# Other slots and paired products in a software-pipelined attention and feed-forward kernel

## The chip, the cores and the metric

One core of one Trainium2 chip runs the whole program. The metric is device time in microseconds (us) from the start of the program to its end, the median of three runs. A profile of one more execution gives what each engine did: TensorE (PE, with PEld for its weight loads), VectorE (DVE), ScalarE (ACT), GpSimd (POOL) and SyncE (SP), which issues all the DMAs.

## The reference

A pre-norm transformer block over 16 sequences of 512 tokens, model width 256, all in float32:

```
x = x + attn(layernorm(x))
x = x + ffn(layernorm(x))

attn: c_q = h W_DQ + b, c_kv = h W_DKV + b            # 32 wide each
      q = [c_q W_UQ + b , c_q W_QR + b]               # 8 heads of 128 + 32
      k = [c_kv W_UK + b, h W_KR + b (one for all heads)]
      v = c_kv W_UV + b
      softmax(q k^T / sqrt(160)) v, heads joined, W_O + b_O
ffn:  Wq = clip(round(W / (mean|W| + 1e-5)), -1, 1)   # for W1 and W2
      relu(x Wq1^T + b1) Wq2^T + b2                   # 256 -> 1024 -> 256
```

## The kernel before

**Folded weights.** Since c_q and c_kv are only 32 wide, W_UQ, W_UK and W_QR are folded once into a small matrix A (held as A1 and a rounding remainder A2), and W_UV with W_O into M. A head's scores then need a contraction over 106 rows: the keys KS (three blocks of 32 rows that hold high and low parts, two rows with a bias row and its remainder, eight one-hot rows that select a head's maximum) against the queries CQS. The values V are 32 wide, so the product of four heads' weights with V fills the 128 output partitions of one bank, 32 for each head; TensorE does that as a group of column-tiled matmuls. Matmuls marked fp32r take one pass of high and one of low parts where exactness is wanted.

**Steps and slots.** The batch is software-pipelined. Step s (from -2 to 17) works on four sequences at once: it prepares the input, queries and keys of sequence s+2, takes the row maxima of s+1, computes scores, exponentials and products of s, and the output projection and feed-forward layers of s-1 and s-2. Steps 2 to 13 are complete and run in a hardware loop, two per turn. Each step has 32 slots. In slot n TensorE issues, in this order:
- the score pass ST(n) (L898, bank n % 2), whose exponential ScalarE writes to E (L542);
- a task of TASKS_A, if there is one: X0 and X1 transpose the normalised input, K projects it, G0, G1 and GB make the keys of heads 0 to 3, of heads 4 to 7 and the bias row, V the values, R turns the maxima. All write the single bank GA;
- the maximum pass MX(n + LEAD) (L910, two banks), whose row maximum VectorE takes (L694). Pass m waits for the maximum of pass m - 2;
- a task of TASKS_F: O0, O1 output projection, T0, T1 transposes of the second normalised input, H0 to H7 first feed-forward layer, Y0 to Y3 second. All write the single bank GF, each waits until the one before has been read;
- at n = 0 and 16 the `sums` (row sums of four heads, 16 column-tiled matmul instructions in two groups of eight, L872 and L874) and, at n = 1, 5, 9, ..., one `product` (eight instructions, L883).

Every engine runs the same slots in its own order: V_AT gives (slot, 0 = ahead of the slot's maximum or 1 = behind it) for VectorE's tasks, S_AT the slots of ScalarE's normalisations, G_AT those of GpSimd's. In a slot, ScalarE does the exponential first, then the normalisation, then the A task, then the F task. The engines' queues are strictly in order: what stands behind a waiting instruction waits too.

**Chains that come up below.** Normalisation: VectorE takes statistics of xln in two halves ("ln stats a", "ln stats b", the latter with aggregate and variance `vareps`), GpSimd the power -0.5 ("pow"), VectorE `nmr` ("ln nmr"), ScalarE scales ("ln a", "ln b", two tiles each), TensorE transposes (X0). Keys: TensorE, ScalarE (high part), VectorE (low part, which frees GA), then twelve DMAs within SBUF (`keys`) and one from a DRAM buffer, `gscr`, for the bias rows (`key_rows`). Attention normalisation: sums, VectorE LT, rec, back (transpose, reciprocal, transpose), un (product with bank U). First layer: TensorE H, ScalarE relu (L612), VectorE copy to hh (L781), GpSimd subtraction to hl (L449). GpSimd also adds the exponentials of three of four key tiles (`esum`, L469).

**Set-up.** Steps -2 and -1 also fold the weights: `query_weights` in step -2, and `other_weights` in step -1, which makes M and battn, and clips, rounds and transposes W1 and W2 (L647, L649, L857, L524).

Of the kernel before, what the change touches and what calls it, by code (L numbers as in the profile page):

```python
# [5 lines left out]
F32 = mybir.dt.float32  # L6
# [5 lines left out]
P = 128  # L12
# [12 lines left out]
V_AT = {"LT1": (1, 0), "rec1": (1, 1), "H4": (2, 0), "back1": (2, 0), "un1": (2, 1), "G1": (3, 0),  # L25
# [36 lines left out]
def layer_kernel(nc, x, W_DQ, b_DQ, W_UQ, b_UQ, W_DKV, b_DKV, W_UK, b_UK, W_UV, b_UV, W_QR, b_QR, W_KR, b_KR,  # L62
# [22 lines left out]
    with ctx:  # L85
# [14 lines left out]
        ones32 = sb("ones32", [P, 32])  # L100
        neghalf = sb("neghalf", [P, NT])
# [44 lines left out]
        ob = sb("ob", [P, 2, D])  # L146
# [3 lines left out]
        w1n = Ef[:, 0:2048].rearrange("p (n d) -> p n d", n=NF)  # L150
        w2n = Ef[:, 2048:4096].rearrange("p (n f) -> p n f", n=KD)
        wo = Ef[:, 4096:6144].rearrange("p (h n) -> p h n", h=H)
        wuq = Ef[0:DC, 6144:7168]
        wuk = Ef[0:DC, 7168:8192]
        Sf = esum[:, :, :].rearrange("p h s -> p (h s)")
        wuv = Sf[0:DC, 0:1024]
        LQ = Sf[:, 1024:1288].rearrange("p (h c) -> p h c", h=H)
        RK = Sf[:, 1288:1544].rearrange("p (h c) -> p h c", h=H)
        uvT = Sf[:, 1544:1800].rearrange("p (h c) -> p h c", h=H)
        X0f = x2[0][:, :, :].rearrange("p t d -> p (t d)")  # L160
        AF = X0f[:, 0:GCOLS]
# [12 lines left out]
        brow = X1f[0:H, 512:896].rearrange("h (k p) -> h k p", k=3)
        b1row = X1f[0:H, 896:1024]
        wabs = hid[:, :, :].rearrange("p f s -> p (f s)")
        onehot = un[0:H, :, :].rearrange("k g s -> k (g s)").rearrange("k (h p) -> k h p", h=H)

# [7 lines left out]
        TURN = (U, GF, ST[1], ST[0])  # L186
# [5 lines left out]
        w_f1 = sem("w_f1")  # L192
        w_f2 = sem("w_f2")
# [14 lines left out]
        su_pe = sem("su_pe")  # L208
        su_dve = sem("su_dve")
        su_act = sem("su_act")  # L210
# [39 lines left out]
        o_sent = [sem(f"o_sent{i}") for i in range(2)]  # L250
# [7 lines left out]
        N_QK, N_QR, N_K, N_F2, N_O = 4, 2, 8, 3, 4  # L258
# [72 lines left out]
        def _(sp):  # L331
# [19 lines left out]
            at = loads(w_f1)  # L351
            at(w1n, W1.rearrange("(n p) d -> p n d", p=P))
# [4 lines left out]
            at = loads(w_f2)  # L357
            at(w2n, W2.rearrange("(n p) f -> p n f", p=P))
            at(b1row, b1.rearrange("(n p) -> n p", p=P))
            at(b2row[:, :], b2.rearrange("(a n) -> a n", a=1).broadcast_to([P, D]))  # L360
# [4 lines left out]
            at(bot, b_O.rearrange("(a n) -> a n", a=1).broadcast_to([P, D]))  # L365

# [11 lines left out]
            def send(st, t):  # L378
                sp.wait_ge(y_free, (st.s - 2) * NT + t + 1)
                sp.dma_start(out[bass.ds(st.s - 2, 1), t * P:(t + 1) * P, :].rearrange("a p d -> p (a d)"),  # L380
                             ob[:, t % 2, :]).then_inc(o_sent[t % 2], 16)

            def step(st):
# [5 lines left out]
                if st.mx:  # L389
                    p = 1 - st.par  # L390

                    sp.wait_ge(ga_free, a_index(st, "G1") + 1)
                    sp.dma_start(CQS[p][0:3 * DC, :].bitcast(F32), CQX[p][0:3 * DC, :].bitcast(F32)).then_inc(cqs_in, 16)
                    sp.wait_ge(g_sent, (s + 2) * 16)
                    key_rows(p, 1)
                    keys(p, 1)
                if st.ffn:
                    send(st, 0)
                    send(st, 1)
                if st.a:  # L400

                    sp.wait_ge(ga_free, a_index(st, "G0") + 1)
# [617 lines left out]
```

## Time and profile before

| | |
|---|---|
| median of three runs | 1065.94 us (1063.87 to 1066.99) |
| the profiled execution, own time / span | 1064.33 / 1062.1 us |
| TensorE busy | 943.7 us, 89% |
| VectorE, ScalarE, GpSimd busy | 714.9, 545.7, 587.2 us |
| up to the first score pass | 87 us |
| one step of the loop | 60.34 us (from one copy into CQS at 248.22 to the eleventh after it at 911.95) |
| mean granted TensorE clock | 0.979 of full speed |

A granted clock of 1.00 is 2.4 GHz, 0.50 is 1.2 GHz. Matmuls overlap in the array and their ends are modelled, so the distance between two starts tells what one costs, and its duration does not. Idle time of an engine is shown with the instruction whose end released it.

### The profile page before, as it was taken

The numbers are of one execution on the slowest core, as the hardware profiler recorded it, in microseconds if no ns is written. First come the engines' busy times: TensorE is split into PE (matmuls) and PEld (weight loads), VectorE is DVE, ScalarE is ACT, GpSimd is POOL, SyncE is SP. The second block draws the span as 40 slices with busy tenths as digits, with TensorE's granted clock in tenths as the row PEclk, the third lists the DMA queues.
The fourth block names the chain that finished last, engine by engine and source line by source line (L and its number), as shares of the span: only waits on it lengthen the run. The fifth ranks groups of instructions, "written<-read, shape, count | busy, mean of one in ns | idle before, by whom it ended". The sixth has DMA issues, their size and how long they took to land.

```text
span 1062.1 us, 17255 instructions
## 1 busy us (share of the span) xinstructions
PE 943.7 (89%) x5034; PEld 566.4 (53%) x5034; DVE 714.9 (67%) x1361; ACT 545.7 (51%) x966; POOL 587.2 (55%) x450
## 2 busy tenths in 40 slices
PE   4487899899999989899998989999998989999897
PEld 2154344565656555465555555565655646564566
DVE  2366658767677676867677676767777676764364
ACT  2234446555555555646465555555465555646432
POOL 1003535737486674737576573747576473759550
PEclk9988989999999999999999999999999999999998
DMA  7212212112021213112131312202121311110100
GB/s 180 74 43 63 72 38 72 39 44 77 25 78 48 81 38 86 44 34 76 28 82 43 86 38 66 64 25 77 37 82 38 91 38 46 56 47 2 40 14 27
DMA packets 51927, 59.39 MB, mean 56 GB/s; under 512 B 9920, under 2 KB 37376, under 8 KB 51808
## 3 DMA queue, kind: packets, MB, share of 16 engines
q1 hardware_dynamic: 51872, 58.80, 20.4%
q14 instruction: 39, 0.32, 0.1%
q8 instruction: 16, 0.26, 0.1%
HBM read 21.28 MB, written 8.91 MB: 28 GB/s over the span
## 4 chain that ended last, share of the span: by engine, by line
PE 66%; DVE 16%; issue 6%; ACT 5%; SPq 2%; DMA 2%; POOL 1%; DVEq 0%; ACTq 0%; POOLq 0%
PE bMX L910 9%; PE bST L898 9%; PE bU L883 9%; PE bGF L989 5%; PE bGF L990 5%; PE bGF L980 4%; DVE shift L694 4%; PE bGF L981 3%; PE bL L872 3%; PE bGA L939 3%; PE bL L874 3%; PE bGF L968 3%; DVE hh L781 2%; SPq L371 2%; ACT xln L547 2%
## 5 line engine op out<-in xcount | busy, mean ns | idle before, releaser
L694 DVE TENSOR_REDUCE shift<-bMX 128x1 fp32r<-128x512 f32 x512 | 346.9, 687 | 179.1 <-PE bMX L910 176.0
L542 ACT ACTIVATE E<-bST 128x512 f32<-128x512 f32 x512 | 295.5, 595 | 282.5 <-PE bST L898 271.2
L910 PE MATMUL bMX<-KS,CQX 98*128 98x512 f32 x512 | 232.0, 457 | 35.9 <-DVE shift L694 21.2
L469 POOL TENSOR_TENSOR esum<-E 128x512 f32<-128x512 f32 x128 | 162.9, 1285 | 129.3 <-ACT E L542 127.6
L898 PE MATMUL bST<-CQS,KS 106*128 106x512 f32 x512 | 229.3, 450 | 0.0
L898 PEld LDWEIGHTS bST<-CQS,KS 106*128 106x128 f32 x512 | 97.5, 191 | 147.8 <-issue 70.5
L469 POOL TENSOR_TENSOR esum<-esum,E 128x512 f32<-128x512 f32 x128 | 163.5, 1289 | 22.5 <-ACT E L542 22.5
L449 POOL TENSOR_TENSOR hl<-hid,hh 128x512 fp32r<-128x512 f32 x116 | 152.9, 1328 | 22.3 <-DVE hh L781 22.3
L910 PEld LDWEIGHTS bMX<-KS,CQX 98*128 98x128 f32 x512 | 100.1, 197 | 85.8 <-DVE shift L694 50.6
L472 POOL TENSOR_TENSOR x<-x,b2row 128x1024 f32<-128x1024 f32 x16 | 38.3, 2395 | 191.4 <-ACT yln L555 191.4
L883 PE MATMUL bU<-E,V 128*32 128x512 f32 x1024 | 139.8, 618 | 0.0
L989 PE MATMUL bGF<-w2T,hh 128*128 128x256 f32 x464 | 116.4, 288 | 6.5 <-POOL hl L449 3.3
L612 ACT ACTIVATE hid<-bGF,b1col 128x512 f32<-128x512 f32 x119 | 81.9, 689 | 72.9 <-PE bGF L981 72.8
L990 PE MATMUL bGF<-w2T,hl 128*128 128x256 f32 x464 | 115.9, 287 | 0.0
L781 DVE CAST hh<-hid 128x512 fp32r<-128x512 f32 x128 | 99.5, 777 | 15.0 <-ACT hid L612 15.0
L980 PE MATMUL bGF<-yh,w1T 128*128 128x512 f32 x238 | 98.2, 413 | 12.0 <-DVE yl L778 10.4
L989 PEld LDWEIGHTS bGF<-w2T,hh 128*128 128x128 f32 x464 | 90.4, 195 | 9.3 <-issue 7.7
L981 PE MATMUL bGF<-yl,w1T 128*128 128x512 f32 x238 | 93.9, 395 | 0.0
L990 PEld LDWEIGHTS bGF<-w2T,hl 128*128 128x128 f32 x464 | 90.6, 195 | 2.3
L738 DVE STREAM_TRANSPOSE un<-bL 128x512 f32<-128x512 f32 x32 | 23.0, 718 | 60.6 <-PE bL L874 60.6
L980 PEld LDWEIGHTS bGF<-yh,w1T 128*128 128x128 f32 x238 | 44.9, 189 | 34.8 <-DVE yl L778 14.4
L968 PE MATMUL bGF<-M,un 128*128 128x256 f32 x248 | 59.6, 383 | 1.9 <-DVE un L748 1.6
(157 smaller groups left out, 1076.3 us busy)
## 6 DMA issues: line engine op xcount, KB each, us to landing
KS<-gst SPq DMA_DIRECT2D x384, 64.0 KB
xln<-in_L_attn_h_t SPq DMA_DIRECT2D x16, 512.0 KB, 4.2
x<-in_L_attn_h_t SPq DMA_DIRECT2D x16, 512.0 KB, 3.7
out<-ob SPq DMA_DIRECT2D x64, 128.0 KB, 1.7
CQS<-CQX SPq DMA_DIRECT2D x16, 192.0 KB, 2.5
E<-in_L_ffn_W SPq DMA_DIRECT2D x2, 1024.0 KB, 6.0
E<-in_L_attn_W_O SPq DMA_DIRECT2D x1, 1024.0 KB
gscr<-grow SPq DMA_DIRECT2D x16, 32.0 KB
```

Source lines behind the costliest of these rows:

```text
L449: g.tensor_tensor(hl[:, f, :], hid[:, f % 4, :], hh[:, f, :], ALU.subtract).then_inc(hl_done, 1)
L469: g.tensor_tensor(esum[:, j, :], first, E[:, kt, j, :], ALU.add).then_inc(es_done, 1)
L542: a.activation(E[:, kt, j, :], ST[n % 2][:, :], ACT.Exp, scale=SCALE).then_inc(e_done, 1)
L694: v.reduce_max(shift[p][:, t, KM + head:KM + head + 1], MX[m % 2][:, :], AX.X).then_inc(mx_done, 1)
L781: v.tensor_copy(hh[:, i, :], hid[:, i % 4, :]).then_inc(hh_done, 1)
L883: last = mm(U[j * DC:(j + 1) * DC, :], V[p][:, kt, :], E[:, kt, j, :], start=(kt == 0), stop=(kt == NT - 1))
L898: mm(ST[n % 2][:, :], KS[st.par][:, gr * G + j, kt * P:(kt + 1) * P], CQS[st.par][:, :], start=True, stop=True).then_inc(st_full, 1)
L910: mm(MX[m % 2][:, :], CQX[p][:, t * P:(t + 1) * P], KS[p][0:KM, head, :], start=True, stop=True).then_inc(mx_full, 1)
L980: mm(bk[:, :], w1T[:, k, f], yh[:, k, :], start=(k == 0), stop=False)
L981: last = mm(bk[:, :], w1T[:, k, f], yl[:, k, :], start=False, stop=(k == KD - 1))
L989: mm(bk[:, 0:D], hh[:, f, q], w2T[:, f, :], start=(f == 0), stop=False)
L990: last = mm(bk[:, 0:D], hl[:, f, q], w2T[:, f, :], start=False, stop=(f == NF - 1))
```

## The change

- TASKS_A, TASKS_F, LEAD, V_AT, S_AT and G_AT are other tables. The key tasks stand in slots 1 (G1), 14 (GB) and 16 (G0); maximum passes run five slots ahead, not four.
- `product` is called for two key tiles at a time: tiles 2 and 3 directly behind the sums (n = 0 for the group of the step before, n = 16), tiles 0 and 1 at n = 8 and 24.
- The second pass of the key tasks uses all 128 rows: A2's lower 64 rows are set to zero once.
- `other_weights` is split. Output weights stay in step -1. The inner weights W1 and W2 are loaded in step -1 into hid, yln and x2[1], and their magnitudes, clips and transposes are spread over the slots of step 0.
- SyncE issues the bias rows and keys of heads 4 to 7 ahead of the copy of the queries, writes `gscr` before the keys of heads 0 to 3 and reads it directly behind them. Transfers of keys stay within SBUF. Outputs have four buffers, and 1 to 3 are sent after those keys.
- GpSimd adds battn to the residual in slot 1 of the following step, not in slot 29.

```diff
-TASKS_A = {1: "G1", 3: "V", 9: "X0", 11: "X1", 13: "K", 16: "G0", 18: "GB", 30: "R"}
-TASKS_F = {0: "H4", 2: "H5", 4: "H6", 6: "H7", 8: "O0", 10: "O1", 12: "Y0", 14: "Y1", 16: "Y2", 18: "Y3",
-           20: "T0", 22: "T1", 24: "H0", 26: "H1", 28: "H2", 30: "H3"}
-LEAD = 4
+TASKS_A = {1: "G1", 4: "V", 8: "X0", 10: "X1", 12: "K", 14: "GB", 16: "G0", 29: "R"}
+TASKS_F = {2: "H4", 4: "H5", 6: "H6", 8: "H7", 10: "O0", 12: "O1", 14: "Y0", 17: "Y1", 18: "Y2", 20: "Y3",
+           21: "T0", 22: "T1", 23: "H0", 25: "H1", 27: "H2", 29: "H3"}
+LEAD = 5
-V_AT = {"LT1": (1, 0), "rec1": (1, 1), "H4": (2, 0), "back1": (2, 0), "un1": (2, 1), "G1": (3, 0),
-        "ln stats a": (3, 1), "H5": (4, 0), "ln stats b": (4, 1), "H6": (6, 0), "ln nmr": (7, 0), "H7": (8, 0),
-        "O0": (9, 0), "O1": (11, 0), "ln2 stats": (12, 1), "Y0": (13, 1), "K": (14, 0), "Y1": (15, 0),
-        "ln2 nmr": (15, 1), "LT0": (17, 0), "G0": (17, 0), "rec0": (17, 1), "Y2": (17, 1), "back0": (18, 0),
-        "un0": (18, 1), "GB": (19, 0), "Y3": (19, 1), "T0": (21, 0), "T1": (23, 0), "H0": (26, 0), "H1": (28, 0),
-        "H2": (30, 0), "H3": (31, 1)}
-S_AT = {"ln a": 7, "ln b": 8, "ln2 a": 17, "ln2 b": 18}
-G_AT = {"pow": 6, "pow2": 14, "b2": 19, "battn": 29, "H4": 3, "H5": 5, "H6": 7, "H7": 9, "H0": 27, "H1": 29, "H2": 31,
+V_AT = {"LT1": (0, 1), "rec1": (0, 1), "back1": (1, 0), "un1": (1, 1), "G1": (2, 0), "H4": (3, 0),
+        "ln stats a": (3, 1), "ln stats b": (4, 0), "H5": (5, 0), "ln nmr": (6, 0), "H6": (7, 0), "H7": (9, 0),
+        "O0": (11, 0), "K": (13, 0), "O1": (13, 0), "ln2 stats": (13, 1), "Y0": (15, 0), "GB": (15, 0),
+        "ln2 nmr": (16, 0), "LT0": (16, 1), "rec0": (16, 1), "back0": (16, 1), "G0": (17, 0), "un0": (17, 0),
+        "Y1": (18, 0), "Y2": (19, 0), "Y3": (21, 0), "T0": (22, 0), "T1": (23, 0), "H0": (24, 0), "H1": (26, 0),
+        "H2": (28, 0), "H3": (30, 0)}
+S_AT = {"ln a": 6, "ln b": 7, "ln2 a": 17, "ln2 b": 18}
+G_AT = {"battn": 1, "pow": 5, "pow2": 15, "b2": 20, "H4": 4, "H5": 6, "H6": 8, "H7": 10, "H0": 25, "H1": 27, "H2": 29,
         "H3": 31}
...
-            at = loads(w_f1)
-            at(w1n, W1.rearrange("(n p) d -> p n d", p=P))
...
+                    key_rows(p, 1)
                     keys(p, 1)
+                    sp.dma_start(CQS[p][0:3 * DC, :].bitcast(F32), CQX[p][0:3 * DC, :].bitcast(F32)).then_inc(cqs_in, 16)
...
+                if st.a:
+                    sp.wait_ge(ga_free, a_index(st, "G0") + 1)
+                    keys(st.par, 0)
+                    sp.wait_ge(g_sent, (s + 3) * 16)
+                    key_rows(st.par, 0)
+                if st.ffn:
+                    for t in range(1, NT):
+                        send(st, t)
...
+            g.memset(A2[0:W, :].bitcast(F32), 0.0).then_inc(o_sent[3], 16)
...
                     if n == 0 and st.out:
                         sums(s - 1, 1)
+                        product(s - 1, 1 - st.par, 1, 2)
+                        product(s - 1, 1 - st.par, 1, 3)
                     if n == 16 and st.sm:
                         sums(s, 0)
-                    if n == 1 and st.out:
-                        product(s - 1, 1 - st.par, 1, NT - 1)
-                    if n >= 5 and n % 4 == 1 and st.sm:
-                        product(s, st.par, (n - 5) // 16, (n - 5) // 4 % NT)
+                        product(s, st.par, 0, 2)
+                        product(s, st.par, 0, 3)
+                    if n in (8, 24) and st.sm:
+                        product(s, st.par, n // 16, 0)
+                        product(s, st.par, n // 16, 1)
                     if not st.full and s == -1:
-                        other_weights(n)
+                        output_weights(n)
+                    if not st.full and s == 0:
+                        inner_weights(n)
...
-                    last = mm(GA[:, :], A2[W:2 * W, c:c + P], T2[W:2 * W, :], start=False, stop=True)
+                    last = mm(GA[:, :], A2[:, c:c + P], T2[:, :], start=False, stop=True)
```

Of the new `inner_weights`, which calls for step 0 on each engine: ScalarE takes the magnitudes of W1 in slot 0 and of W2 in slot 2 (2048 and twice 1024 elements a row), TensorE sums them over the partitions in slot 5, VectorE makes the two factors in slot 6 and clips in slots 7 to 13, and TensorE transposes eight groups of four tiles in slots 14, 16, ..., 28, each read by ScalarE one slot later, all through GF.

## Rows read from the trace of the kernel before

**Rows 1.** by stage: us, busy of PE, PEld, DVE, ACT, POOL (count), granted clock, DMA share, GB/s
```profile
0.00:87.00 87.00, 50.09 (x216) 28.72 (x216) 41.90 (x87) 26.34 (x45) 4.35 (x16) 0.94 0.39 98
...
248.20:911.95 663.75, 616.63 (x3367) 372.28 (x3367) 480.38 (x913) 365.60 (x650) 412.42 (x309) 1.00 0.20 56
```

**Rows 2.** timeline of TensorE around a step's first sums: start, duration, instruction
```profile
491.85 0.39 PE L980 MATMUL bGF<-yh,w1T 128*128 128x512 f32 x1
492.08 0.40 PE L981 MATMUL bGF<-yl,w1T 128*128 128x512 f32 x1
492.41 1.06 PE L872 MATMUL bL<-esum,ones 128*32 128x512 f32 x8
493.29 1.04 PE L874 MATMUL bL<-E,ones 128*32 128x512 f32 x8
494.26 0.50 PE L898 MATMUL bST<-CQS,KS 106*128 106x512 f32 x1
494.60 0.40 PE L945 MATMUL bGA<-T,A 128*128 128x512 f32 x1
494.93 0.50 PE L946 MATMUL bGA<-T,A 64*128 64x512 f32 x1
495.36 0.50 PE L910 MATMUL bMX<-KS,CQX 98*128 98x512 f32 x1
495.78 1.06 PE L883 MATMUL bU<-E,V 128*32 128x512 f32 x8
496.78 0.50 PE L898 MATMUL bST<-CQS,KS 106*128 106x512 f32 x1
```

**Rows 3.** TensorE timeline, one loop step; in brackets idle time and releaser
```profile
506.46 0.50 PE L910 MATMUL bMX<-KS,CQX 98*128 98x512 f32 x1 [1.05 <-DVE shift L694]
...
510.82 0.66 PE L934 MATMUL bGA<-ident,xln 128*128 128x128 f32 x4 [0.96 <-ACT xln L547]
...
536.37 0.66 PE L974 MATMUL bGF<-ident,yln 128*128 128x128 f32 x4 [0.64 <-DVE ob L790]
...
541.11 0.47 PE L980 MATMUL bGF<-yh,w1T 128*128 128x512 f32 x1 [0.57 <-DVE yl L778]
```

**Rows 4.** timeline of VectorE, and one row of GpSimd, in that step
```profile
503.62 0.74 DVE L668 BATCH_NORM_STATS2 stats<-xln 128x6 f32<-128x256 f32 x2
...
504.81 1.00 DVE L678 TENSOR_SCALAR vareps<-mv 128x4 f32<-128x4 f32 x1
505.73 0.68 DVE L694 TENSOR_REDUCE shift<-bMX 128x1 fp32r<-128x512 f32 x1
506.33 0.41 DVE L781 CAST hh<-hid 128x512 fp32r<-128x512 f32 x1
...
507.26 0.91 DVE L682 SCALAR_TENSOR_TENSOR nmr<-mv,rstd 128x4 f32<-128x4 f32 x1
...
504.51 1.28 POOL L449 TENSOR_TENSOR hl<-hid,hh 128x512 fp32r<-128x512 f32 x1
```

**Rows 5.** page, costliest groups: count, busy us, mean ns, idle before
```profile
L612 ACT ACTIVATE hid<-bGF,b1col 128x512 f32<-128x512 f32 x119 | 81.9, 689 | 72.9 <-PE bGF L981 72.8
```

**Rows 6.** K on TensorE and its last reader on VectorE
```profile
518.45 1.88 PE L939 MATMUL bGA<-xT,wk 128*128 128x512 f32 x4
...
522.55 0.74 DVE L756 SCALAR_TENSOR_TENSOR CQX<-bGA,bkc,CQX 32x512 fp32r<-32x512 f32 x1
```

**Rows 7.** T1 on TensorE and its last reader on VectorE
```profile
539.00 0.60 PE L974 MATMUL bGF<-ident,yln 128*128 128x128 f32 x4
...
540.27 0.69 DVE L778 TENSOR_TENSOR yl<-bGF,yh 128x512 fp32r<-128x512 f32 x1 [0.38 <-ACT yh L606]
```

**Rows 8.** two stretches of step 1; columns as in the first group
```profile
143.10:145.00 1.90, 0.18 (x1) 0.00 (x0) 1.90 (x3) 0.83 (x2) 0.00 (x0) 1.00 0.00 0
146.90:153.50 6.60, 6.60 (x19) 3.59 (x20) 5.92 (x16) 3.00 (x7) 6.03 (x5) 0.50 0.43 105
```

**Rows 9.** groups of instructions, each shape apart
```profile
L647 DVE TENSOR_SCALAR E<-E,x 128x2048 f32<-128x2048 f32 x2 | 2.6, 1283 | 0.0
```

More of the change, by code:

```diff
@@ L249, in layer_kernel @@
         hl_late = sem("hl_late")
-        o_sent = [sem(f"o_sent{i}") for i in range(2)]
+        o_sent = [sem(f"o_sent{t}") for t in range(4)]
         def wait(eng, s, value):
@@ L392, in step @@
                     sp.wait_ge(ga_free, a_index(st, "G1") + 1)
-                    sp.dma_start(CQS[p][0:3 * DC, :].bitcast(F32), CQX[p][0:3 * DC, :].bitcast(F32)).then_inc(cqs_in, 16)
-                    sp.wait_ge(g_sent, (s + 2) * 16)
                     key_rows(p, 1)
                     keys(p, 1)
[L397 to L402, printed above, removed]
-                    keys(st.par, 0)
-                if st.ffn:
-                    send(st, 2)
+                    sp.dma_start(CQS[p][0:3 * DC, :].bitcast(F32), CQX[p][0:3 * DC, :].bitcast(F32)).then_inc(cqs_in, 16)
+                if not st.full and s == -1:
+                    at = loads(w_f)
+                    at(w1n.rearrange("p (n d) -> p n d", n=NF), W1.rearrange("(n p) d -> p n d", p=P))
+                    for i in range(KD):
+                        at(w2n[i], W2[i * P:(i + 1) * P, :])
                 if st.a:
@@ L411, in step @@
                 if st.ffn:
-                    send(st, 3)
-                if st.sm:
-                    if not st.full and s == 0:
-                        sp.wait_ge(su_act, 12)
-                        sp.wait_ge(su_dve, 7)
-                        sp.wait_ge(su_pe, 12)
-                        sp.wait_ge(aw_done, 1)
+                    send(st, 0)
+                if st.a:
[6 more added lines that the diff above has]
+                        send(st, t)
+                if st.sm:
+                    if not st.full and s == 1:
+                        sp.wait_ge(turn_done, 8)
                     if st.ffn:
@@ L422, in step @@
                                  x[bass.ds(s, 1)].rearrange("a (t p) d -> p (a t) d", p=P)).then_inc(xr_in, 16)
[L423 to L425 removed]
             steps(sp, step)
[L427 to L428 removed]
+            for t in range(NT):
+                sp.wait_ge(o_sent[t], 16 * NB + 16)
         @block.gpsimd
@@ L443, in _ @@
                 g.memset(shift[i][:, :, 3 * DC:KM].bitcast(F32), 1.0).then_inc(cst, 1)
-            pool.wait_ge(cst, 6)
+            pool.wait_ge(cst, 5)
+            for t in range(NT):
+                pool.wait_ge(o_sent[t], 16)
+            g.memset(wsum[:, 7:8], 0.0).then_inc(cst, 1)
             def lower(st, f):
@@ L453, in step @@
                 for n in range(SLOTS):
+                    if st.out and n == G_AT["battn"]:
+                        pool.wait_ge(xr_in, s * 16)
+                        g.tensor_tensor(x2[1 - st.par][:, :, :], x2[1 - st.par][:, :, :],
+                                        battn[:, None, :].broadcast_to([P, NT, D]), ALU.add).then_inc(xb_done, 1)
                     if st.a and n == G_AT["pow"]:
@@ L699, in step @@
                     if not st.full and s == -1:
-                        other_weights(n)
+                        output_weights(n)
+                    if not st.full and s == 0:
+                        inner_weights(n)
             def dve_task(st, task):
```

269 lines of the change are left out of this document (138 added, 131 removed).

## The prediction, made before the change was run

> **What bounds the kernel now.** I first read the busy shares by stage [rows 1]: over eleven steps of the loop TensorE is busy 616.63 of 663.75 us at a granted clock of 1.00, so a step lasts 60.34 us and TensorE idles 4.28 us of it. TensorE sets the time, and its price is the distance between starts. I read that in the timeline [rows 2]. A 512-column pass starts 0.23 us after the one before. A group of eight column-tiled instructions (four heads, 32 output columns each) starts 0.33 us after the pass ahead of it, 0.10 more than the pitch; the first of two adjoining groups takes 0.88, the last 0.97 (0.99 to 1.00 when alone), and the pass behind it is followed after 0.34, 0.11 more. The key passes show the same with a 64-row second half: 0.33, 0.43 and 0.42 where three full passes take 0.69.
>
> Third, the waits in that stream [rows 3]: the key maximum pass of slot 7 stands 1.05 us for a VectorE maximum, X0 0.96 for the normalised input, T0 0.64 and H0 0.57 for the single bank bGF. A modelled matmul end lies 0.17 behind the moment at which the next could start, so each of these costs 0.17 more; with V's wait and small ones a step has about 5.3 us of waits and 55.0 us of work.
>
> **What the change takes away.** Isolated groups cost 0.10 + 0.11 for entry and exit and 0.10 for the undisguised last one, 0.30 each. Before there are ten changes into column tiling per step (eight products, two sums), afterwards four (slots 0, 8, 16, 24): 6 x 0.30 = 1.8 us. Three key tasks save 0.33 + 0.43 + 0.42 - 0.69 = 0.49 each by the rows, of which 0.10 belongs to the product behind G1: 3 x 0.4 = 1.2 us. Sum 3.0 us, so 52.0 us of work remain per step. Bounds: 2.0 (the last group gains nothing, key passes half) to 3.6. All of it lies on the engine that sets the end.
>
> **What it adds: waits.** I laid the new slot order over the measured prices. VectorE maxima start 0.60 apart when queued [rows 4]; a maximum releases the pass two positions on. Times below count from the start of the sums in slot 0.
>
> (a) Slots 1 to 6. Sums and two products now form one burst of 0.88 x 3 + 0.97 = 3.6 us, and the next maximum pass comes at 4.45 instead of 2.95 [rows 2]. VectorE starts on it at 4.9, and then has this without a break: three maxima and the normalisation product (4 x 0.60), G1 (0.65), the H4 copy (0.33), statistics a (0.74, 0.66 when queued), statistics b with their aggregate up to the variance (1.19), the variance (0.09) and the next maximum (0.68) [rows 4]. That is 6.0 us, so it ends at 10.9. The pass of slot 6 waits for that last maximum (statistics b now stand ahead of it, at (4,0)), and TensorE is there at 9.4 (three slots of 0.47, two H tasks of 0.93, G1, V and the exits of the burst after 3.6). Wait 1.4 us by the unrounded values. GpSimd adds to it: the variance started at 504.81 beside a subtraction that ran from 504.51 for 1.28 us, and took 1.00 instead of the 0.1 to 0.2 of such a small tile; `nmr` took 0.91 [rows 4]. With that, 2.0 us.
>
> (b) X0. Behind that maximum come the H5 copy, a maximum and `nmr`, ended at 12.0 without GpSimd and 13.1 with it. From the end of `nmr` (508.17) to X0 (510.82) it is 2.65 us today [rows 3, 4]: two normalisations, an exponential, two more. The new order puts the relu of H6 (0.69, [rows 5]) between them, because "ln a" shares slot 6 with H6: + 0.6. X0 can start at 15.2 to 16.4; TensorE has nothing left from 12.4 to 13.2. Wait 2.8 to 3.2 us, against 1.1 now.
>
> (c) GB and G0. K to the end of both VectorE key operations is 4.84 us [rows 6]; K, O1 and the four passes behind them cover, as I estimate it, 4.4 (1.3 + 0.7 up to O1, 1.55 for its eight 256-column instructions, 0.8): GB waits 0.45. VectorE then has O1, a maximum, the second statistics (2.0, as 0.66 + 1.19 + 0.17), a maximum, Y0 and only then GB, because Y0 stands ahead of it at (15,0); these end 9.7 us after K, and TensorE wants G0 at 8.2 (GB, a pass, 16 instructions of 0.12 for Y0, three passes): 1.5 us. Both are new.
>
> (d) bGF. T1 to its VectorE end is 539.00 to 540.96 and H0 follows at 541.11, a chain of 2.1 us [rows 3, 7]. Y3, T0, T1 and H0 now stand in slots 20 to 23 with no free slot between them; a slot's two passes cover 0.5 and the transposes 0.45. T0 waits 0.25, T1 1.05, H0 1.05, and Y2 behind Y1 0.2: 2.6 us, against 1.6 for T0 and H0 now.
>
> (e) The end of a step. H3 is the last task at slot 29 and slots 30, 31 and 0 are bare (0.47 of TensorE, 0.60 of VectorE each). Relu, copy and maximum follow H3 in a row: the sums can start 2.2 us after H3 ends where TensorE wants 1.4. Wait 0.8, with a GpSimd hold of the copy 1.7.
>
> Sum of the waits: 1.4 + 2.8 + 1.9 + 2.6 + 0.8 = 9.5 us at the least, 2.0 + 3.2 + 1.9 + 2.6 + 1.7 = 11.4 with GpSimd in the way. V's wait goes (G1 is one slot earlier on VectorE). A step becomes 61.5 to 63.4 us; I take the middle, 62.4, since GpSimd is busy 62% of the loop [rows 1]. By the Trainium skill (SBUF — State Buffer, "SBUF: two separate sides") the pair of ports that VectorE and GpSimd share is "an exclusive lock, not a bandwidth split"; the 1.00 of the variance agrees. By the Trainium skill one would take the upper end, 63.4.
>
> (f) The clock. At 143.10 to 145.00 TensorE stood for 1.9 us at a granted 1.00, and from 146.90 to 153.50 it was granted 0.50, that is 1.2 GHz [rows 8]. In the loop no wait exceeds 1.3 us and none is followed by this. A wait of 2.8 to 3.2 us, with one of 1.4 to 2.0 shortly ahead, is beyond the one that was followed by it. Price: nothing to 6.6 / 2 = 3.3 us a step; I take half, 1.7. So 64.1 us, 3.8 more than now; twelve full steps (2 to 13): + 45 us.
>
> **Outside the loop.** The inner weights leave step -1 (two clips of 1.28 each on VectorE and two passes that I put at the same, eight groups of transposes) [rows 9] for step 0, where no inner layer runs; they return about half of what they save. The row memory trip of the keys now runs beside the key transfers. The first 87 us (up to the first score pass) shrink by nothing to 12; I take 6. The extra ScalarE sums of magnitudes in slots 0 and 2 of step 0 hold its exponentials. Steps 0, 1, 14, 15 and the end gain what (c) and pairing give and pay part of (d) and (e): - 3 (from - 8 to + 6). Four output buffers and later sends hide: a send waits for nothing today. SyncE's keys(0), 12 issues, now lie ahead of sends 1 to 3 and of the reload of x2; the reload's reader moves a slot past the step's end, so nothing waits.
>
> **Sum.** Against the profiled execution (span 1062.1, own time 1064.3; the runs' median is 1065.9): 1064.3 + 45 - 6 - 3 = 1100 us.
>
> **Rivals.**
> 1. The clock stays (chance 0.20). Twelve steps at 62.4: + 25 - 9 = 1080 us. For it: VectorE is busy 72% of the loop [rows 1], not all of it, and a wait that is cut into several has stayed without a fall. Against it: the stage at 146.90. The Trainium skill (TensorE: Matmul & The Clock Gate, "What's actually happening") says for modelling that "the ramp penalty is <1% of a typical kernel span"; by this it would be at most 1091 in place of 1100.
> 2. The other side: faster (0.28). The mechanism is the burst of slot 0: while TensorE spends 3.6 us on it, VectorE and ScalarE empty their queues, and the statistics could slide into that gap if the input comes early enough in their order; then (a) and (b) stay at today's 1.4 + 1.1, and (e) vanishes in the same way. The sign turns where the waits of a step stay under 8.3 us (5.3 + 3.0). With (a) to (e) at today's size a step is 57.3: 12 x -3.0 - 9 = 1019 us. Against it: the orders on VectorE and ScalarE are fixed lists, and (c) and (d) follow from chains whose length today's rows show.
> 3. What is saved passes into waits one for one (0.10): waits of 8.3, within half a microsecond a step; 1055 to 1070 us. This is also the case in which the pairing does less than the rows of isolated groups say.
> The main case, as worked out, has 0.42; its own range is 1082 to 1125.
>
> **How the numbers follow.** About 0.3% (3 us) is what a measurement of this kernel tells from no change. Faster: 0.28 and 0.04 of rival 3. Same: 0.05. Slower: 0.42 + 0.20 + 0.01. The range leaves out the lower half of rival 2 and the top of the main case: 1030 to 1122 us.
>
> **What would show it.** Right: sums followed by a product with 0.88 and no gap; L945 and L946 both 0.23; a step of 61.5 to 65 us; X0 waiting over 2.5 us on xln with a granted 0.5 behind it; G0 waiting on the VectorE GB copy; T1 and H0 each waiting about 1 us on yl. Wrong: a step below 60.3, or X0 waiting under 1.5 us, which says that the VectorE chain (a) is shorter than I laid it; or stalls at the maximum pass of slot 27 for the key transfers, which I cost at nothing: from G0 to their first use it is 12 slots today and 11 afterwards, but with Y1 more in between.

## The result, and the profile after

The changed kernel is slower: 1156.05 us median (1145.44 to 1166.18, 4 runs) against 1064.9 (1063.73 to 1066.99, 4 runs), ratio 1.082, interval 1.0743 to 1.0897. A run more than 1.5% above the fastest of its kernel, here that of 1166.18, counts as slow and stays out of this comparison. I had said 1100 and at most 1122. The sign and most of the waits were right, the size was not.

The profiled execution took 1145.44 us (span 1143.6, mean granted clock 0.922; before 0.979). I mark a step by ScalarE's copy of the shift rows (task R). First three such rows of the timeline of after, then three of before.

```profile
83.95 0.59 ACT L595 ACTIVATE CQS<-bGA 10x512 fp32r<-10x512 f32 x1 [12.92 <-PE bGA L980]
...
199.97 0.59 ACT L595 ACTIVATE CQS<-bGA 10x512 fp32r<-10x512 f32 x1
...
989.51 0.59 ACT L595 ACTIVATE CQS<-bGA 10x512 fp32r<-10x512 f32 x1
```
```profile
86.41 0.59 ACT L588 ACTIVATE CQS<-bGA 10x512 fp32r<-10x512 f32 x1 [2.03 <-PE bGA L953]
...
187.50 0.59 ACT L588 ACTIVATE CQS<-bGA 10x512 fp32r<-10x512 f32 x1
...
911.95 0.59 ACT L588 ACTIVATE CQS<-bGA 10x512 fp32r<-10x512 f32 x1
```

The twelve full steps take 789.5 us in place of 724.5: 65.1 of the 81.1 us between the two profiled executions, 5.4 a step. The other 16 lie outside, nearly all of them in steps 0 and 1. The windows of after show it by stage; columns as in [rows 1].

```profile
199.97:989.51 789.54, 679.10 (x3674) 427.42 (x3673) 527.60 (x998) 392.89 (x708) 447.64 (x337) 0.95 0.19 52
83.95:138.18 54.23, 43.94 (x190) 24.83 (x190) 37.63 (x61) 31.17 (x56) 23.59 (x18) 0.78 0.20 54
138.18:199.97 61.79, 50.49 (x225) 26.09 (x224) 37.66 (x73) 30.26 (x56) 26.61 (x21) 0.83 0.18 47
```
```profile
659.07:723.35 64.28, 54.64 (x309) 34.99 (x308) 43.92 (x85) 32.70 (x60) 36.57 (x29) 1.00 0.19 53
```

The second fence is one of three steps in which the clock stayed at 1.00: 64.28 us (the others took 64.28 and 64.90), against a mean of 65.8. So 1.3 to 1.5 us a step are clock, and 3.9 to 4.1 are there without it. TensorE's waits in that step, in its timeline:

```profile
663.00 0.49 PE L932 MATMUL bMX<-KS,CQX 98*128 98x512 f32 x1 [1.26 <-DVE shift L709]
674.73 0.50 PE L932 MATMUL bMX<-KS,CQX 98*128 98x512 f32 x1 [1.76 <-DVE shift L709]
679.67 0.66 PE L961 MATMUL bGA<-ident,xln 128*128 128x128 f32 x4 [2.81 <-ACT xln L552]
692.12 0.50 PE L972 MATMUL bGA<-T,A 128*128 128x512 f32 x1 [0.35 <-DVE CQX L773]
696.97 0.50 PE L972 MATMUL bGA<-T,A 128*128 128x512 f32 x1 [1.24 <-DVE grow L778]
712.23 0.66 PE L1001 MATMUL bGF<-ident,yln 128*128 128x128 f32 x4 [0.94 <-DVE yl L795]
714.39 0.47 PE L1007 MATMUL bGF<-yh,w1T 128*128 128x512 f32 x1 [1.03 <-DVE yl L795]
```

These seven are 9.4 us, with 0.17 each 10.6, where [rows 3], V's wait and a smaller one made 5.3. The stream between them, from the first sums on, answers to [rows 2]:

```profile
663.42 1.06 PE L894 MATMUL bL<-esum,ones 128*32 128x512 f32 x8
664.30 1.04 PE L896 MATMUL bL<-E,ones 128*32 128x512 f32 x8
665.16 1.90 PE L905 MATMUL bU<-E,V 128*32 128x512 f32 x16
666.99 0.50 PE L920 MATMUL bST<-CQS,KS 106*128 106x512 f32 x1
667.33 0.40 PE L972 MATMUL bGA<-T,A 128*128 128x512 f32 x1
667.56 0.39 PE L973 MATMUL bGA<-T,A 128*128 128x512 f32 x1
667.79 0.39 PE L932 MATMUL bMX<-KS,CQX 98*128 98x512 f32 x1
```

The burst is 3.57 us (663.42 to 666.99), and both halves of G1 now take one pitch. VectorE and GpSimd ahead of the longest waits, the counterpart of [rows 4]:

```profile
671.62 1.40 DVE L683 BATCH_NORM_STATS2 stats<-xln 128x6 f32<-128x256 f32 x4
...
673.47 0.61 DVE L693 TENSOR_SCALAR vareps<-mv 128x4 f32<-128x4 f32 x1
673.99 0.68 DVE L709 TENSOR_REDUCE shift<-bMX 128x1 fp32r<-128x512 f32 x1
674.16 1.02 POOL L463 TENSOR_TENSOR rstd<-vareps,neghalf 128x4 f32<-128x4 f32 x1
...
675.52 0.93 DVE L697 SCALAR_TENSOR_TENSOR nmr<-mv,rstd 128x4 f32<-128x4 f32 x1
```

From 671.62 to 673.99 VectorE does nothing but statistics, and the next maximum pass waits for the reduction behind them. Last, two stretches around a fall of the clock in another step. Columns as in [rows 1]: the slot 6 wait, 1.75 us ahead of 738.46, lies in the first, X0 with a wait of 1.90 in the second.

```profile
736.50:739.40 2.90, 1.15 (x5) 0.81 (x5) 2.82 (x11) 1.29 (x3) 2.79 (x4) 1.00 0.42 102
739.60:749.40 9.80, 7.90 (x30) 3.83 (x28) 3.89 (x6) 4.89 (x9) 6.90 (x6) 0.50 0.21 54
```

### The profile page after: what moved, and what is told of

It is laid out like the page before. It is cut to its first block, busy times and chain, and to the rows that moved or that the text cites. A ratio compares the mean times of both kernels' runs of the same rounds, so it can differ in the third digit from the quotient of the medians.

```text
span 1143.6 us, 17257 instructions
## 1 busy us (share of the span) xinstructions
PE 950.4 (83%) x5036; PEld 593.5 (52%) x5036; DVE 719.8 (63%) x1363; ACT 537.4 (47%) x968; POOL 586.3 (51%) x452
## 4 chain that ended last, share of the span: by engine, by line
PE 53%; DVE 20%; issue 11%; ACT 9%; POOL 3%; SPq 1%; DVEq 1%; DMA 1%; ACTq 0%; POOLq 0%
PE bU L905 10%; DVE shift L709 6%; PE bMX L932 5%; PE bST L920 5%; PE bGF L1016 4%; PE bGF L1017 4%; PE bGF L1007 3%; DVE stats L683 3%; PE bL L894 3%; PE bGF L1008 3%; PE bL L896 3%; PE bGA L966 2%; PE bGF L995 2%; ACT xln L552 2%; POOL esum L476 2%
## 5 line engine op out<-in xcount | busy, mean ns | idle before, releaser
L547 ACT ACTIVATE E<-bST 128x512 f32<-128x512 f32 x512 | 288.9, 595 | 323.2 <-PE bST L920 312.2
L709 DVE TENSOR_REDUCE shift<-bMX 128x1 fp32r<-128x512 f32 x512 | 343.2, 684 | 141.7 <-PE bMX L932 139.8
L932 PE MATMUL bMX<-KS,CQX 98*128 98x512 f32 x512 | 238.7, 471 | 60.0 <-DVE shift L709 44.2
L932 PEld LDWEIGHTS bMX<-KS,CQX 98*128 98x128 f32 x512 | 104.6, 205 | 111.2 <-DVE shift L709 80.4
L905 PE MATMUL bU<-E,V 128*32 128x512 f32 x1024 | 130.5, 630 | 0.0
L1007 PE MATMUL bGF<-yh,w1T 128*128 128x512 f32 x238 | 102.5, 431 | 18.9 <-DVE yl L795 17.4
L1016 PEld LDWEIGHTS bGF<-w2T,hh 128*128 128x128 f32 x464 | 90.2, 194 | 18.4 <-DVE ob L807 7.4
L1008 PE MATMUL bGF<-yl,w1T 128*128 128x512 f32 x238 | 99.3, 417 | 0.0
L905 PEld LDWEIGHTS bU<-E,V 128*32 128x32 f32 x1024 | 31.7, 116 | 77.5 <-issue 74.7
L807 DVE TENSOR_TENSOR ob<-bGF,x 128x256 f32<-128x256 f32 x58 | 24.5, 423 | 58.7 <-PE bGF L1017 58.7
L466 POOL TENSOR_TENSOR rstd<-vareps,neghalf 128x4 f32<-128x4 f32 x16 | 16.3, 1020 | 85.9 <-DVE vareps L693 85.9
```

Of the source, the lines that this page charges most:

```text
L547: a.activation(E[:, kt, j, :], ST[n % 2][:, :], ACT.Exp, scale=SCALE).then_inc(e_done, 1)
L709: v.reduce_max(shift[p][:, t, KM + head:KM + head + 1], MX[m % 2][:, :], AX.X).then_inc(mx_done, 1)
L905: last = mm(U[j * DC:(j + 1) * DC, :], V[p][:, kt, :], E[:, kt, j, :], start=(kt == 0), stop=(kt == NT - 1))
L932: mm(MX[m % 2][:, :], CQX[p][:, t * P:(t + 1) * P], KS[p][0:KM, head, :], start=True, stop=True).then_inc(mx_full, 1)
L1007: mm(bk[:, :], w1T[:, k, f], yh[:, k, :], start=(k == 0), stop=False)
L1008: last = mm(bk[:, :], w1T[:, k, f], yl[:, k, :], start=False, stop=(k == KD - 1))
```

## The experiments

All times are medians; each ratio is to the kernel before on the same chip, where that took 1063.4 to 1064.7 us. "Half maxima" means that each maximum is taken over half of its columns and the exponent is scaled down by 64, so the output differs; the question is only what a shorter VectorE reduction does to the time.

### The parts of the change, one at a time

**128-row key passes alone**, in the kernel before:
```
-  mm(GA[:, :], A2[W:2 * W, c:c + P], T2[W:2 * W, :], ...)
+  mm(GA[:, :], A2[:, c:c + P], T2[:, :], ...)      # upper rows of A2 zeroed once
```


> The kernel before with one part alone: the second pass of each key task uses all 128 rows (A2's lower 64 rows are zero), slots as before. If the entry and exit of the 64-row pass are paid as the rows of before show (about 0.4 us a key task, three a step, some 14 steps), the time falls by 10 to 20 us, to about 1050. If the saving only lengthens the waits that follow, it stays within 3 us of 1065.

1049.08 us, ratio 0.9863 (0.9832 to 0.9895), and a step of 59.2 in place of 60.3. The 1.2 us a step that the rows gave are there, and this part alone is faster than both kernels.

**Paired products alone**, in the kernel before with its old slots:
```
   if n == 0 and st.out:
       sums(s - 1, 1)
+      product(s - 1, 1 - st.par, 1, 2)
+      product(s - 1, 1 - st.par, 1, 3)
...
+  if n in (8, 24) and st.sm:        # tiles 0 and 1; no single products
```


> The kernel before with the paired products alone (tiles 2 and 3 behind the sums, tiles 0 and 1 at n = 8 and 24), slots as before. Theory 'slots': pairing itself is good, 1.8 us of work a step less, and the time falls by 10 to 30 us, to 1035 to 1055. Rival 'burst': the 3.6 us stretches of sums and products starve ScalarE and VectorE and are what costs; then it is slower than 1065, by 15 us or more.

1139.05 us, ratio 1.0688 (1.0651 to 1.0725). The rival held: pairing alone costs 74 us, and no slot was moved. TensorE's waits for maxima go from 21.2 us in all, in 36 places, to 65.9, and V's wait doubles from 16.0; two rows of e2's list of waits (us in all, times, longest):

```profile
PE bMX L910 <- DVE shift L694: 65.9, 81, 1.6
PE bGA L952 <- DVE gst L766: 32.3, 16, 2.8
```

One of e2's steps ran at a clock of 1.00 throughout:

```profile
719.09:783.51 64.42, 55.06 (x308) 34.76 (x307) 46.73 (x84) 32.59 (x59) 37.55 (x29) 1.00 0.20 53
```

Its listed waits are 9.35 us in eleven places, with 0.17 each 11.2; 53.2 us of work remain. A step of before has 55.0 and 5.3. So pairing did save its 1.8 us of work, and brought 5.9 us of waits; the fall of the clock in e2's other steps, whose mean is 66.2, adds 1.8.

**The pairs, one place at a time**, in the kernel before: only tiles 0 and 1 at slots 8 and 24; only tiles 2 and 3 behind the sums.

> The kernel before with the products of tiles 0 and 1 paired at slots 8 and 24; tiles 2 and 3 stay single, at slots 13, 17, 29 and 1. All four pairs together cost 74 us. If a product of about 1 us in a slot of its own is cover for VectorE's maxima (0.60 us each against some 0.47 us of TensorE in a slot with a score and a maximum), bare runs of slots 1 to 7 and 9 to 12 cost part of it: 1085 to 1115. If it is the long burst behind the sums that costs, this pair is nearly free: 1060 to 1080.

> The kernel before with the products of tiles 2 and 3 behind the sums of slots 16 and 0; tiles 0 and 1 stay single, at slots 5, 9, 21, 25. If lost cover costs, the other part of the 74 us: 1090 to 1120, with a wait for a maximum near 1.5 us shortly before the sums. If only the pair at 8 and 24 costs, 1055 to 1075. If the two parts don't add (each alone brings most of the waits), both this run and the one with the near pair are above 1110.

The near pair: 1097.96 us, from runs of 1087.05, 1089.27, 1106.64 and 1116.4, of which the higher two had lower clocks (0.938 and 0.928 against 0.961 and 0.957); by the lower two it costs 24 to 26 us. The pair behind the sums: 1091.47 (ratio 1.0271, 1.0237 to 1.0305), 28 us. Both lie in the ranges of lost cover, but together the parts make some 53 us and all four pairs 74. In steps at a clock of 1.00 it is 62.1 and 61.6 us where before has 60.3 and e2 64.4: 1.8 + 1.2 against 4.1. The pairs cost more together than apart.

**128-row passes and tile 3 directly behind the sums**, the other tiles single:
```
       sums(s, 0)
+      product(s, st.par, 0, 3)
```


> The kernel before with 128-row G passes and the product of tile 3 directly behind the sums (slots 16 and 0 in place of 17 and 1), the others single: a burst of one product and the sums, 2.7 us. The 128-row passes alone gave 1049.1. If order inside a burst matters little and cover is kept, 1043 to 1055; if every lengthening of the burst behind the sums costs, 1060 to 1085.

1077.28 us, ratio 1.0135 (1.0114 to 1.0157): inside the second forecast. Moving one product by a slot, out of slots 17 and 1 that are then bare, costs 28 us against the 1049.08.

**The whole change with its pairs undone**:
```
-  if n in (8, 24) and st.sm:  (two products)
+  if n in (5, 9, 13, 21, 25, 29) and st.sm:
+      product(s, st.par, n // 16, (n - 5) // 4 % NT)   # tile 3 behind the sums
```


> The kernel after with its pairs undone: tile 3 directly behind the sums, tiles 0, 1, 2 single in slots 5, 9, 13, 21, 25, 29; all else as changed. If the loss is the pairing's lost cover, it goes back by about what pairing cost in the kernel before (74 us): 1065 to 1100, a full step near 61, and the maximum's wait of 1.75 us in slot 6 falls under 1 us. If the other slots and the three-slot bunches of hidden work cost by themselves, it stays above 1120.

1085.71 us, ratio 1.021 (1.0187 to 1.0234). 70 us go back, as expected, though a step takes 62.1 us and not near 61; the slot 6 wait is 0.57, but X0 still waits 2.81. What the tables cost without the pairs can be set beside e7, which has the same products in before's slots: its 1077.28 and the 3 us that the other parts cost (e12, below) make 1080, so it is some 5 us.

**The whole change with before's tables and lead**, pairs kept, and **the same with single products in before's slots** (what stays then is the 128-row passes, inner weights, keys' traffic and output buffers):

> The kernel after with the slot tables and LEAD of before (GpSimd's battn stays in slot 1): pairing, full rows, inner weights in step 0 and the order of the transfers are all in. Theory 'slots': the tables carry the loss, so this runs at 1015 to 1045 us. Rival 'burst' or 'inner weights and transfers': it stays above 1080.

> The kernel after with its products single in before's slots and with before's tables and lead: what stays of the change is the 128-row passes, the inner weights in step 0, the keys' tasks within SBUF and the four output buffers. The 128-row passes alone gave 1049.1. If the rest neither gains nor loses, 1044 to 1056; if the prologue's low clock and the moved weights cost (the term of the sum that I had at minus 9 and that came out near plus 16), 1058 to 1075.

1108.89 us, ratio 1.0424 (1.0393 to 1.0456), in the range of the rival (above 1080): the tables don't carry all of the loss. And 1051.81, ratio 0.9874 (0.984 to 0.9907), in the range of no gain and no loss. Against e1 these parts cost 3 us. A step of e3 at a clock of 1.00:

```profile
447.22:509.74 62.52, 54.00 (x308) 34.95 (x307) 44.60 (x84) 32.30 (x60) 37.38 (x29) 1.00 0.21 57
```

Its listed waits are 8.53 us in twelve places, 10.6 with 0.17 each, so 52.0 us are work.

**Only the first half of the tables as before** (to slot 13: V in 3, X0 in 9, statistics with a maximum between them, multipliers in 7; GB in 15):

> The kernel after with the tables of slots 0 to 13 as before (statistics with a maximum between, multipliers in slot 7, X0 in slot 9, X1 in 11, K in 13, H4 to O1 two slots earlier), GB in slot 15, and the second half, the lead of 5 and the pairs as changed. Theory A, the first half makes the tables' loss: the waits in slot 6 (1.75) and at X0 (2.8) fall, 1100 to 1120. Theory B, the second half (G0 behind grow 1.2, T0, T1, H0 in one bunch) makes it: over 1135.

1135.71 us, ratio 1.0676 (1.0641 to 1.0711): just inside B (over 1135), but the first half has its part too. The ladder is then complete:

| step of the ladder | median, us | adds |
|---|---|---|
| kernel before | 1064 to 1065 | |
| 128-row passes (e1) | 1049.1 | -15 |
| weights, keys' traffic, buffers (e12) | 1051.8 | +3 |
| paired products (e3) | 1108.9 | +57 |
| tables, second half, and lead of 5 (e13) | 1135.7 | +27 |
| tables, first half (all) | 1156.05 | +20 |

The prices depend on the order. On this ladder the tables come behind the pairs and cost 47 us; with six products single (e7 to e8) they cost some 5, and the pairs then 70. Pairs and tables are expensive together.

### Why the pairs cost

**Half maxima**, in the kernel before, in the paired one (e2), in the changed one:
```
-  v.reduce_max(shift..., MX[m % 2][:, :], AX.X)
+  v.reduce_max(shift..., MX[m % 2][:, 0:S // 2], AX.X)
```


> The kernel before with each maximum taken over half of its columns (and the exponent scaled down by 64, so that E stays finite): a maximum should take about 0.33 us in place of 0.60. The base for the paired twin. 1035 to 1062 by each theory: only the waits for maxima (21 us in all in the kernel before) can go.

> The paired products in the kernel before, again with half maxima and the same scale. Theory cover: pairing costs 74 us because bare slots run TensorE into VectorE's 0.60 us maxima; with 0.33 us maxima VectorE keeps up in a bare slot, and pairing costs under 20 us over its twin. Rival, the bursts by themselves (3.6 us of sums and two products in which nothing is handed to VectorE and ScalarE, and later chains behind them): it still costs 50 us or more. In between, both take part.

> The kernel after with half maxima and the same scale. Theory cover: the slot 6 wait of 1.75 us goes, and with it what makes the clock fall; 1085 to 1110, and the X0 wait of 2.8 us stays. If the slots of the hidden work set the time by themselves, over 1130.

1069.8 us (ratio 1.0046, 1.0028 to 1.0063), 1061.71 (0.998, 0.9955 to 1.0004) and 1150.91 (1.0806, 1.0769 to 1.0842). Paired, the kernel is 8 us faster than its unpaired twin, as cover allows. The groups of VectorE, first in e2, then in the same kernel with half maxima (count, busy, mean ns, idle before), and last the row of its list of waits:

```profile
L694 DVE TENSOR_REDUCE shift<-bMX 128x1 fp32r<-128x512 f32 x512 | 338.6, 681 | 195.3 <-PE bMX L910 194.1
```
```profile
L694 DVE TENSOR_REDUCE shift<-bMX 128x1 fp32r<-128x256 f32 x512 | 209.8, 417 | 239.8 <-PE bMX L910 235.8
```
```profile
PE bMX L910 <- DVE shift L694: 12.6, 18, 1.3
```

A reduction of 0.42 in place of 0.68 us takes 77 us off the paired kernel and nothing off the one before. The first number of the three missed its forecast: with less VectorE work the kernel before became 5 us slower, its X0 wait going from 19.4 to 31.5 us in all and the clock in its loop from 1.00 to 0.97 (step 61.45 us). In the changed kernel the median is 5 us lower, which lies inside that kernel's spread, and my forecast of 1085 to 1110 missed: there the slot 6 pass still waits 1.83 us behind the statistics, however short a maximum is.

**Work put back where the single products stood**, in e2:
```
+  for _ in range(4 if n % 4 == 2 else 0):
+      mm(ST[n % 2][:, :], ...)           # overwritten by the score pass
   mm(ST[n % 2][:, :], ...).then_inc(st_full, 1)
```


> The kernel before with paired products (1139.1), and four more passes of a score, 0.93 us, ahead of the scores of slots 2, 6, 10 to 30, that is where a single product stood; the score pass overwrites them. This is 8 x 0.93 x 16 = 119 us of extra TensorE work. If it is the cover missing from those slots that made pairing cost 74 us, the waits go and most of the extra work is paid by them: 1064 + 119 - 8 = 1175, range 1160 to 1195. If the bursts cost by themselves, the extra work comes on top: 1240 to 1260.

1129.14 us, ratio 1.0616 (1.0586 to 1.0645): 512 more passes, and 10 us less than e2. Below both forecasts. A stretch of e17's loop, and then eleven steps of e2's:

```profile
254.00:950.00 696.00, 655.07 (x3623) 435.20 (x3622) 465.67 (x892) 353.71 (x628) 399.09 (x298) 1.00 0.19 51
```
```profile
254.31:983.46 729.15, 628.85 (x3368) 393.14 (x3367) 515.38 (x914) 358.04 (x649) 412.70 (x309) 0.96 0.19 51
```

A step takes 65.1 us with 7.4 us of useless work in it, and 66.2 without. Its listed waits fall from 9.4 us (7.7 in two of the twelve steps) to 3.8 (V from 2.04 to 1.14, the longest for a maximum from 1.64 to 1.06), and the clock no longer falls. At an equal clock the comparison is 65.1 to 64.4: the useless work is paid by waits all but 0.7 us, and what makes the kernel faster is the clock.

### What the tables cost

> The kernel after with before's tables and lead (1108.9), with half maxima and the scaled exponent. In the kernel before the paired products with half maxima took 1061.7; less the 128-row passes' 15 us that gives 1046. If the lost cover is all that pairing costs in these slots: 1040 to 1060, and the second half of the tables then costs over 60 us (e14 1123.6) even where VectorE has slack, by its waits for grow and yl. Over 1085: something else of the rest takes part.

> The same with half maxima and the scaled exponent. With the changed tables half maxima brought 5 us, in the kernel before with pairs 77. If both causes are lost cover and the statistics' block, now that the block is gone the half maxima bring 30 us or more: 1060 to 1090. If the second half holds the time, it stays within 15 us of the run above.

Pairs with before's tables and half maxima: 1059.21 us (0.9941, 0.9912 to 0.997). With the second half of the tables and the lead as changed: 1123.55 (runs of 1103.24, 1116.25, 1123.55, 1127.98 and 1129.75). By the lower two of these runs, the second half and the lead cost 44 to 57 us here, by the median 64: they keep their loss where VectorE has slack. The list of e14, taken from the run of 1103.24, has

```profile
PE bGA L972 <- DVE grow L778: 18.9, 16, 1.5
PE bGF L1007 <- DVE yl L795: 17.3, 16, 1.7
...
PE bGF L1001 <- DVE yl L795: 14.3, 15, 1.2
```

which are 50 us; in e18 grow isn't listed, and the two for `yl` make 16.5, but there TensorE also waits 16.3 us for `ob` in the same bank, which e14 has in 0.6. So the waits explain some 18 us of the loss, and the rest isn't divided. e18 came out in its forecast (1040 to 1060). e14 is clear of the range of 30 us or more (1060 to 1090); its median is within 15 us of e13, its lower two runs are not.

**One maximum between the halves of the statistics**, all else as changed:
```
-  "ln stats b": (4, 0)
+  "ln stats b": (4, 1)
```


> The kernel after with one maximum between the two halves of the statistics (ln stats b one place later), nothing else. The block of VectorE ahead of slot 6 shrinks from 2.5 to 1.8 us, but the variance, the multipliers and X0 come 0.7 us later: the slot 6 wait should fall to about 1.1 and X0's rise to about 3.4. If only the sum of waits counts, 1150 to 1160; if the wait of 1.75 is what makes the clock fall and the X0 wait doesn't, 1125 to 1140; if the longer X0 wait makes it fall more, over 1160.

1177.88 us, ratio 1.1068 (1.1021 to 1.1115): the third case. Its timeline in one step has

```profile
628.58 0.50 PE L932 MATMUL bMX<-KS,CQX 98*128 98x512 f32 x1 [0.56 <-DVE shift L709]
633.28 1.11 PE L961 MATMUL bGA<-ident,xln 128*128 128x128 f32 x4 [3.96 <-ACT xln L552]
```

The two waits together are as long as before (4.52 against 4.57), and the kernel is 22 us slower. None of its twelve full steps stays at a clock of 1.00 (0.93 to 0.97), where three of the changed kernel's do; over the run it is 0.907 against 0.922. So here one long wait was worse than two shorter ones.

**X0's wait filled**, all else as changed: twelve passes ahead of X0 in steps 0 to 13.
```
+  for _ in range(12):
+      mm(GA[:, :], A1[:, H:H + P], T2[:, :], start=True, stop=True)
   pe.wait_ge(xln_done, st.s + 3)
```


> The kernel after, with twelve passes added on TensorE ahead of X0 in steps 0 to 13, whose result X0 overwrites: they fill the wait for the normalised input and change nothing else, about 2.8 us of work a step in a wait of 2.8. If the lowered clock behind that wait costs what the records of after suggest (1.5 to 2.5 us a step), the granted clock stays near 1.00 in the loop, a step falls from 65.8 to about 64.3 us and the time falls by 20 to 40 us. If the clock is no cause, a step stays or grows by up to 0.5 us.

1149.8 us, ratio 1.0793 (1.0768 to 1.0818). I had expected 20 to 40 us less. X0's wait is gone and the mean clock rises from 0.922 to 0.947, but the median is only 6 us lower, inside the changed kernel's spread, so no gain is shown. The clock stays at 1.00 in two of the twelve steps, which take 64.3 us as forecast; in the others it still falls, and the mean step is 66.1. The slot 6 wait, which comes first, is still 1.74.

### A version that beats both kernels

The kernel before with 128-row passes and V one slot later:
```
-  TASKS_A = {1: "G1", 3: "V", ...
+  TASKS_A = {1: "G1", 4: "V", ...
```


> The kernel before with 128-row G passes (1049.1) and V in slot 4 in place of 3, so that the wait for VectorE's copy of G1 (16 us in all, 1.0 a step) is covered by the score, the maximum and H6 of a slot. 1036 to 1046 if nothing comes in its place; the same as 1049 if the next maximum waits instead, since VectorE is the one that is late.

1041.24 us, ratio 0.9783 (0.9748 to 0.9818). Three waits of one of its steps:

```profile
605.65 0.62 PE L950 MATMUL bGA<-selc,T 128*128 128x32 f32 x4 [0.42 <-DVE gst L767]
612.36 0.50 PE L911 MATMUL bMX<-KS,CQX 98*128 98x512 f32 x1 [0.77 <-DVE shift L695]
616.49 0.66 PE L935 MATMUL bGA<-ident,xln 128*128 128x128 f32 x4 [1.66 <-ACT xln L548]
```

V waits 0.42 in place of 0.90 in e1, the maximum 0.77 in place of 1.07; X0 took 0.7 of it back (0.96 to 1.66). Such a step takes 58.77 us where e1 has 59.18, but in three of twelve the clock fell to 0.97, so the mean of the full steps is e1's; of the 4 us between the two profiled executions 3 lie in steps 0 and 1.

## Why the prediction was right in direction and wrong in size

**The layout of the waits was right.** (a) The slot 6 pass was to wait 1.4 to 2.0 us: 1.76, starting 11.3 us after the sums where I had said 10.9. (b) X0 2.8 to 3.2: 2.81, at 16.25 after them (15.2 to 16.4). (c) GB 0.45 and G0 1.5: 0.35 and 1.24. (d) Y2, T0, T1, H0 together 2.6: 1.97, T1 and H0 alone. (e) 0.8 to 1.7: 1.26. V's wait is gone. By the sum rule of the prediction that is 10.6 against 9.5 to 11.4. GpSimd did lengthen the small VectorE operations, 0.61 for the variance (0.17 at its shortest) and 0.93 for `nmr`: the variance ended at 674.08, and the subtraction that GpSimd ran beside it (1.26 from 672.79) at 674.05. By the Trainium skill (SBUF — State Buffer, "SBUF: two separate sides") the shared port pair is an exclusive lock, and these rows agree.

**The step that failed first: what a step takes besides its listed waits.** I took 3.0 us of work off a step, to 52.0, and let the new slots add the waits (a) to (e) and nothing else. At a clock of 1.00 the changed kernel's step less its waits is 64.28 - 10.6 = 53.7. The saving itself was priced rightly: the key passes gave 1.2 (e1), the pairs 1.8 (e2), and with before's tables a step has just the 52.0 (e3). What failed is the premise on the tables: with them TensorE loses 1.7 us a step in stretches too short to be listed as waits. Counted from start to next start, less listed waits, the 32 score and 32 maximum passes of a step take 18.4 us, and 17.1 in e3's. The one step of e13 at 1.00 has 53.6 too (64.08 less 10.5), so the loss comes with the second half of the tables and the lead of 5. Why, no run shows. That is also the whole difference between the 64.1 forecast and the 65.8 measured, since the waits came within 0.2 of the middle of their range and the clock within 0.4: 1.7 us x 12 = 20 us.

**The second: outside the loop.** I had -9, it was +16. Step 1 is 61.8 us in place of 51.3, step 0 54.2 in place of 49.8. In step 1 the granted clock averages 0.83 (before 0.93), in step 0 0.78 (before 0.83). I had priced the falling clock for the twelve full steps alone, though the waits (a) to (e) stand in step 1 too, and [rows 8] had shown the fall in just that step. Of the inner weights, step 0 got clips of 0.7 to 2.2 us among its chains; but e12, which has the moved weights with before's tables and single products, takes 51.7 and 51.4 us for the two steps, so they make some 2 of these 15 us, and pairs and tables the rest. Against my -9 the term is off by 25 us.

**The clock in the loop** was priced well in size, 1.7 us a step predicted and 1.3 to 1.5 measured; half of a bound was a guess, though, and its place was wrong. Nine of the eleven falls in the full steps began within about 2 us behind the slot 6 wait, the other two near wait (e), and none behind X0's. Where X0 waited its full 2.81, in three steps, the clock stayed at 1.00; where it fell, X0 waited 1.38 to 2.34. Nor does the length of the slot 6 wait decide: it is 1.74 to 1.78 in all twelve. By the Trainium skill (TensorE: Matmul & The Clock Gate, "What's actually happening") the ramp penalty is below 1% of a typical span for modelling, which stands there beside the slow first matmuls of a kernel. The loop alone lost 12 x 1.3 to 1.5, 16 to 18 us or 1.5%, so for falls like these the measurement decides. The last 11 us are between the profiled execution (1145.4) and the median; the other runs had granted clocks of 0.908 to 0.914 against 0.922, and a forecast made against one execution doesn't contain that.

So for the profiled execution: 1100 + 20 + 25 = 1145.

**What the prediction didn't see, though its sum held much of it, is which part costs.** It gave pairing a saving of work, rightly, but few waits (the burst in (a), the bare slots in (e)), and let the slot tables carry the others. The experiments turn that round: pairing alone costs 74 us in the old slots (57 with the rest of the change). The waits stood where I had laid them, but the new tables are not what makes their sum: e3, with before's tables, has 10.6 us of them too, in other places. [Rows 4] had the reason: queued maxima start 0.60 apart, and a bare slot takes TensorE 0.47. A single product of about 1 us in every fourth slot let VectorE catch up; it was cover, not only cost. Pairing leaves seven slots in a row without one, in which TensorE runs into VectorE. Three runs show it: with half maxima pairing costs nothing against its twin (e10), and with the rest of the change 7 us over e12 in place of 57 (e18, whose own twin wasn't run); and 119 us of empty work put in those places is paid by the waits all but 0.7 us a step (e17). That shows it for before's slots. Under the changed tables half maxima bring 5 us at most (e11), since there the statistics block stands ahead of the same pass; there the 70 us between e8 and the change are shown to be the pairs' and not through which of lost cover and late chains.

**The rivals.** Rival 1 (the clock stays, 1080) fell: 0.95 over the full steps. Rival 2 (the gap of the burst lets the queues empty, 1019) fell: in e2 the gap is there and V and the maxima wait longer. Rival 3's idea, that what is saved passes into waits, holds for the pairs in its direction, but it had no term for lost cover: 1.8 us saved brought 5.9 of waits. Key transfers at slot 27, costed at nothing, cost nothing: TensorE's waits for them stay in the prologue (14.3 us, 2 in all).

**Still open:** what the 1.7 us a step are that the tables add outside the listed waits; why tables and pairs cost so much more together (47 against some 5 us); and why the second half of the tables costs 44 us or more with half maxima (e18 to e14) and 27 with full ones (e3 to e13). The clock and what VectorE has queued differ, and no run divides them.

## What to carry to other kernels

Where one engine feeds another through two buffers, compare the pitch of each before work is bunched: if the consumer's is longer (0.60 against 0.47), an isolated piece of other work can be cover, and saving its entry can cost more than it brings (here 5.9 us of waits for 1.8 of work). Take a change apart into its edits, and in more than one order; here the smallest one, 128-row passes, was worth 15 us and the rest lost 107. And count waits by place as well as by sum, in the steps at the ends too, since the time they cost through the clock isn't in proportion to their length.

## What the runs showed of the hardware that I hadn't expected

Extra TensorE work can shorten a kernel: 512 passes more, 1129.1 us in place of 1139.1, the loop's granted clock 1.00 in place of 0.96. Less VectorE work can lengthen it: 1069.8 in place of 1064.4, the loop's clock 0.97 in place of 1.00. And with the same sum of two waits (4.5 us), one of 3.96 and one of 0.56 cost 22 us more over the kernel than 2.81 and 1.76. The length of a wait alone didn't tell whether the clock would fall: of twelve waits of 1.74 to 1.78 us, each in the same place of its step, nine had a fall right behind them and three had none.
